# GpSimd makes the high halves of the even steps in the second attention's main pass

### What is the reference?

```python
def _L1_attn_ref(hidden_states, W_attn, b_attn, P_q, P_k, P_v, W_back, W_proj, b_proj):
    B, S, D, DC, H = (4, 512, 192, 96, 12)
    HD = DC // H
    b, s, _ = hidden_states.shape
    qkv = hidden_states @ W_attn + b_attn
    q, k, v = jnp.split(qkv, 3, axis=-1)
    q = q @ P_q
    k = k @ P_k
    v = v @ P_v
    ...
    scores = jnp.einsum('bhqd,bhkd->bhqk', qh, kh) / jnp.sqrt(jnp.float32(HD))
    causal = jnp.tril(jnp.ones((s, s), dtype=scores.dtype))
    scores = scores * causal + -10000.0 * (1.0 - causal)
    weights = jax.nn.softmax(scores, axis=-1)
    ctx = jnp.einsum('bhqk,bhkd->bhqd', weights, vh)
    ...
    return out
```

### What does the change do?

GpSimd makes the high half of the four even steps of every turn, by a multiplication with a one-column tile that holds 2^15 and is broadcast. ScalarE makes those of the odd steps alone, and VectorE none. The copies of the values are gone, and TensorE reads them where they lie.

```diff
-                vnow = c.sb("a1_vnow", [P, 2, 2, H, VW], BF16, s2)
-                copied = c.sem("a1c_copied")
+                lift = c.sb("a1_lift", [P, 1], F32, s2)
+                lifting = c.sem("a1c_lifting")
...
+                    @block.gpsimd
+                    def _(pool):
+                        pool.memset(lift[:], LIFT).then_inc(lifting, 1)
+                        pool.wait_ge(lifting, 1)
+                        for i in range(turns):
+                            for n in range(0, 8, 2):
+                                pool.wait_ge(raised[0], i * 4 + n // 2 + 1)
+                                if i or n >= 4:
+                                    pool.wait_ge(mixed[n % 4], i * 2 + n // 4)
+                                nc.gpsimd.tensor_tensor(
+                                    hl[:, n % 4, 0].rearrange("p h q -> p (h q)"),
+                                    e[:, n % 4].rearrange("p h q -> p (h q)"),
+                                    lift[:].to_broadcast([P, 3 * HG * P]), ALU.mult).then_inc(high[0], 1)
...
                             pe.wait_ge(lowered[n % 4], i * 2 + n // 4 + 1)
-                            if n % 4 == 0:
-                                pe.wait_ge(copied, i * 2 + n // 4 + 1)
...
-                                                vnow[:, n // 4, kt, h, :],
+                                                vp[:, 4 * i + 2 * (n // 4) + kt, h, :],
...
-                                if n % 4:
+                                if n % 2:
                                     act.wait_ge(raised[j], i * 4 + n // 2 + 1)
...
-                        def split_high(i, n):
-
-                            dve.wait_ge(raised[0], i * 4 + n // 2 + 1)
-                            dve.wait_ge(mixed[n % 4], i * 2 + n // 4)
-                            v.tensor_scalar(hl[:, n % 4, 0], e[:, n % 4], LIFT, None, ALU.mult).then_inc(high[0], 1)
-
                         def split_low(i, n):
-                            if n % 4:
-                                dve.wait_ge(high[1], i * 6 + 3 * (n // 4) + n % 4)
-                            else:
-                                dve.wait_ge(high[0], i * 2 + n // 4 + 1)
+                            dve.wait_ge(high[n % 2], i * 4 + n // 2 + 1)
...
                         def turn(i):
-                            for img in range(2):
-                                v.tensor_copy(vnow[:, img], vp[:, bass.ds(i * 4 + 2 * img, 2), :, :])\
-                                 .then_inc(copied, 1)
                             for n in range(8):
-                                if n % 4 == 0:
-                                    split_high(i, n)
                                 split_low(i, n)
```

### What does the profiler show before the change?

One profiled execution on the slowest core, in us unless ns is written; L12 is line 12 of the kernel. 1 busy time (PEld: TensorE's weight loads), 2 busy tenths in 40 slices (PEclk: granted clock), 3 DMA queues, 4 the chain that ended last, 5 costly groups with the idle time before them and its releaser, 6 DMA issues. The chain is left out here.

```text
span 1051.5 us, 19299 instructions
## 1 busy us (share of the span) xinstructions
PE 706.9 (67%) x6945; PEld 524.0 (50%) x6946; DVE 738.3 (70%) x1429; ACT 642.4 (61%) x1170; POOL 346.7 (33%) x261
## 2 busy tenths in 40 slices
PE   2975571442797313159998749676876688999984
PEld 1563230221565202149998725232544457899974
DVE  3187999998798889964544465686988986445442
ACT  1257956999676536345555339476994572666664
POOL 6620730000000000047776425293000201477763
PEclk9688555555788655579999969655556699999998
DMA  4013580000541008634343266274000862134332
GB/s 103 9 43 120 180 261 11 8 15 0 192 171 60 0 14 296 187 116 58 58 60 51 36 221 220 96 275 157 2 1 9 304 244 61 33 59 60 56 43 31
DMA packets 61591, 103.12 MB, mean 98 GB/s; under 512 B 9646, under 2 KB 43586, under 8 KB 61522
## 3 DMA queue, kind: packets, MB, share of 16 engines
q1 hardware_dynamic: 45138, 85.67, 24.2%
q0 software_dynamic: 16384, 16.53, 10.7%
HBM read 74.29 MB, written 27.87 MB: 97 GB/s over the span
## 5 line engine op out<-in xcount | busy, mean ns | idle before, releaser
L2029 PE MATMUL m_pu<-m_xgT,m_w 128*128 128x256 f16 (+1 forms) x1380 | 138.9, 260 | 2.7 <-DVE m_xgT L2152 2.6
L2048 PE MATMUL m_py<-m_w,m_hT 128*128 x1404 | 125.8, 247 | 2.7 <-issue 1.2
L2029 PEld LDWEIGHTS m_pu<-m_xgT,m_w 128*128 x1380 | 118.5, 99 | 16.7 <-DVE m_xgT L2152 3.4
L2048 PEld LDWEIGHTS m_py<-m_w,m_hT 128*128 128x128 f16 x1404 | 117.0, 98 | 4.3 <-issue 2.6
L2152 DVE COPY m_xgT<-m_px 128x768 f16<-128x768 f16 (+1 forms) x46 | 22.8, 496 | 114.9 <-PE m_px L1997 114.9
L2160 DVE SCALAR_TENSOR_TENSOR m_hT<-m_pu,m_unit,m_hT 128x512 f16<-128x512 f32 (+1 forms) x138 | 86.4, 663 | 22.8 <-ACT m_hT L2112 22.2
L2119 ACT ACTIVATE m_pu<-m_pu,m_b,m_unit 128x256 f32<-128x256 f32 (+1 forms) x138 | 63.7, 508 | 59.3 <-PE m_pu L2029 58.8
L973 ACT ACTIVATE a_ex<-a_v,a_nb 128x256 bf16<-128x256 f16 x192 | 94.3, 492 | 5.4 <-DVE a_nb L999 5.4
L810 PE MATMUL a_pp<-a_room 16*128 16x256 bf16 x240 | 56.1, 412 | 40.2 <-DVE a_v L987 31.9
L2112 ACT ACTIVATE m_hT<-m_pu,m_unit 128x512 f16<-128x512 f32 (+1 forms) x138 | 81.4, 634 | 0.0
L1963 POOL DMA_INDIRECT m_xg<-xn_d,m_token x70 | 69.8, 998 | 32.6 <-issue 20.3
(11 more groups left out here) (440 smaller groups left out, 1695.9 us busy)
## 6 DMA issues: line engine op xcount, KB each, us to landing
a_room<-in_m_w SPq DMA_DIRECT2D x8, 768.0 KB, 4.2
m_stage<-in_m_w SPq DMA_DIRECT2D x8, 768.0 KB, 5.3
hv_raw<-in_m_w SPq DMA_DIRECT2D x8, 768.0 KB, 6.3
w1h_d<-hv_parts SPq DMA_DIRECT2D x8, 768.0 KB, 4.0
m_w<-w1h_d SPq DMA_DIRECT2D x8, 768.0 KB, 8.1
a_room<-in_m_w SPq DMA_DIRECT2D x8, 576.0 KB, 4.0
m_stage<-in_m_w SPq DMA_DIRECT2D x8, 576.0 KB, 4.9
hv_raw<-in_m_w SPq DMA_DIRECT2D x8, 576.0 KB, 6.0
```

What stands on the lines that cost most here:

```text
L2029: last = nc.tensor.matmul(pu[:, u, q // 2, (q % 2) * w:(q % 2 + 1) * w], w1_bytes[:, bass.ds(e * (2 * W) + up_place(wpart, tail, q), 2 * P ...
L2048: last = nc.tensor.matmul(py[:, j * D:(j + 1) * D], hT[:, u, hpart, q * w + j * P:q * w + (j + 1) * P], w2_bytes[:, bass.ds(e * (2 * FC * ...
```

### How fast was the old version?

| what | us |
|---|---|
| median of three runs | 1041.11 |
| the profiled execution | 1053.25 |
| its span | 1051.5 |
| first exponential of the pass, start | 727.47 |
| last `take` of the pass, start of its last instruction | 798.89 |
| first low half of the second turn, start | 748.89 |
| first low half of the fourth turn, start | 783.83 |
| 728 to 800 us: PE, DVE, ACT, POOL busy | 54.18, 61.55, 63.74, 0.00 |
| `take`, by its three lines L3043, L3046, L3050 | 7.2, 3.5, 4.1 |
| the copies of the values, L3056 | 2.1 |

### Faster or slower?

The kernel now needs 0.92% more time.

The changed kernel takes 1052.86 us (median of four, 1052.00 to 1054.29), against 1040.8 us for the kernel before in the same set. The ratio is 1.0092, 95% interval 1.0059 to 1.0125: slower by 0.6 to 1.25%. That is 12 us between the medians and some 10 us by the ratio; the ratios of this document come with their own interval and need not be the quotient of the two medians.

The account below looks back on a forecast made before the run. VectorE was taken to set the pace, then a way into SBUF shared with GpSimd: low halves, multiplications and last take operations sum to 21.3 us a turn, 3.9 more; four turns add 15.5 us. Forecast 1056 us, range 1034 to 1063.

Parts of the forecast that it names:

- exclusion in SBUF: In the pass, low halves reading two SBUF tensors were expected to exclude GpSimd's multiplications; slower by over 0.5%: 0.73.
- one row: Kernel before: a 72-element VectorE operation took 1.54 us, its neighbour 0.33, ending with GpSimd's; read as a shared SBUF way.
- The price of a turn: Shared way per turn: 8 x 1.354 + 4 x 2.377 us plus about 1.0 us, 21.3 us, 3.9 more than before.
- a subtraction of two tensors of the same size: GpSimd's nearest row, 2.377 us, used as price of each of four multiplications: 9.5 us a turn.
- The eight low halves: VectorE's share of the shared way in a turn: 8 x 1.354 us.
- the four last operations of the `take`s: Last term of a turn on the shared way: about 1.0 us; the rest of the takes fits beside GpSimd.
- Two smaller readings: VectorE's takes put at 3.9 us a turn; VectorE sets the pace with 61.55 us in 72, ScalarE close behind.
- Four equal turns: Whole pass: the 3.9 us added to a turn counted for four turns, giving +15.5 us.
- The strongest way to the other side: Low halves and GpSimd overlap freely: 15.6 to 16.0 us a turn, kernel 1035 us; faster by over 0.5%: 0.22.

### Why was the prediction right, and what it sized wrong?

The change moved the high halves of the even steps to GpSimd and let TensorE read the values in place. In a turn of two images VectorE makes eight low halves (the exponential times 2^15, minus the high half; both inputs lie in SBUF) and four `take`s, each of which ends in a product of 96 elements, also with both inputs in SBUF. The forecast was 1056 us, slower by 15 us; measured were 1052.86 us, a ratio of 1.0092 (1.0059 to 1.0125). Its range, 1034 to 1063 us, held a gain as well as a loss, so that the time lies inside it says little; the direction and the mechanism are what the runs bear out.

**The main cause, as forecast: exclusion in SBUF.** The forecast said that VectorE's low halves, with two inputs in SBUF, and GpSimd's multiplications can't run at the same time. They don't. In the changed kernel GpSimd's multiplication takes 2.11 us at the least and up to 3.32, single low halves 3.26 instead of 1.35 us, and the 96-element operation at the end of a `take` 1.36 us in the median instead of 0.26. Each held instruction ends behind the one that held it: the 96-element operation 0.11 us behind, a low half 1.22 us, and a multiplication about 2 us, nearly its full length. Two runs settle it. With GpSimd filling tiles for 2.05 us instead of reading the exponential (the high half is left out), and all else as in the changed kernel, the kernel took 1037.98 us (ratio 0.9939 to the kernel before). With the multiplication kept and the low half made by a VectorE reduction of equal length that reads the exponential alone (the subtraction is left out), it took 1037.73 us (ratio 0.9933). In both the pass took 65 to 66 us, against 81.4 us with the exclusion and 71.7 us before the change. So the exclusion costs 16 us, of which the relief that the change gives to ScalarE and VectorE pays back 6. It does not hang on a tile that both engines read: beside the reduction both read the exponential and neither is held, and the 96-element operation reads other tiles than GpSimd and is held.

The Trainium skill ("SBUF — State Buffer", "Who interferes with whom") says that a VectorE instruction with two SBUF inputs contends with a GpSimd instruction that reads SBUF, not with one that only writes it, and that the one issued first has the shared pair for its whole instruction. The traces agree: 1354 ns for a low half beside fills, up to 3262 ns beside a multiplication issued before it, and 3.20 us instead of 2.11 for a multiplication issued during a low half.

**The evidence in the kernel before.** The forecast leaned on one row, a VectorE operation of 72 elements that took 1.54 us and ended with a GpSimd operation. The row by itself has no unheld counterpart, but the trace of the kernel with only the values read in place has one, as no GpSimd instruction runs at that moment there:

```profile
709.61 3.09 POOL L2396 TENSOR_TENSOR hv_parts<-hv_raw,hv_parts 128x1536 f16<-128x1536 f32 x1 [1.49 <-ACT hv_raw L2391]
...
713.74 0.20 DVE L2806 TENSOR_SCALAR a_neg<-a_neg 128x72 f32<-128x72 f32 x1
...
714.53 2.36 POOL L2396 TENSOR_TENSOR hv_parts<-hv_raw,hv_parts 128x1152 f16<-128x1152 f32 x1 [1.83 <-ACT hv_raw L2391]
714.65 2.42 DVE L2808 CAST a_parts<-a_neg 128x72 f16<-128x72 f32 x1
```

The same operation takes 0.20 us there, and 1.37 to 1.54 us in the five other traces, each time ending about 0.05 us behind a GpSimd operation. In the trace above it is a cast, 0.33 us long when nothing holds it, that meets GpSimd's operation and takes 2.42 us. So the row did show a hold, but of a VectorE operation with one tensor input. That one with two SBUF inputs is held in the same manner was a step from there, and the runs bore it out. It pays to look at small instructions for this: a hold of over a microsecond is plain on an instruction of 0.3 us.

**The price of a turn was too high.** The forecast was 21.3 us a turn, 3.9 us more than the 17.47 us before; the steady turns took 19.73 us, 2.26 more. Here a term of the sum was mis-sized, not the mechanism. GpSimd's multiplication was priced by a subtraction of two tensors of the same size, 2.377 us; it takes 2.11 us. Four times 0.27 us less is 1.1 us a turn. The eight low halves were priced at their mean duration of 1.354 us, but back to back they follow each other every 1.29 us (5.16 us for four), which is another 0.5 us. The trace of the kernel before has it already:

```profile
783.83 5.16 DVE L3034 SCALAR_TENSOR_TENSOR a_hl<-a_e,a_hl 128x1152 f16<-128x1152 f32 x4
```

With both corrected, 4 x 2.11 + 8 x 1.29 = 18.8 us, and 1.0 us are left to the 19.73 us of a turn. The forecast had 1.0 us there too, for the four last operations of the `take`s. That the two agree is chance: in the steady turns three of these four end with a multiplication, 0.1 us behind it, and what takes the time is the whole last `take` of the turn. From the end of the last multiplication at 782.98 us to the next turn's first low half at 784.21 us pass 1.23 us. Two smaller readings were off and moved nothing: the `take`s are 3.7 us a turn, not 3.9, and ScalarE was called close behind VectorE where it was the busier of the two (63.74 against 61.55 us, 728 to 800 us of the kernel before).

**Four equal turns were assumed.** They are not equal. The multiplications of steps 0 and 2 of a turn run in the turn before it, as the exponentials are ahead; so the first stretch carries six of them and costs 4.2 us more, and the last carries two and costs 1.05 us more. This shifts little: four times 2.26 us would be 9.0 us, and the pass lost 9.7. That it was not the 15.5 us of the forecast comes from the price of a turn.

**The strongest way to the other side was priced well.** If nothing were held, the forecast said, a turn takes 15.6 to 16.0 us and the kernel gains 6 us. The two runs without the exclusion had turns of 15.7 and 15.8 us and gained 0.6 and 0.7%, 6 to 7 us. The longer way over GpSimd, 2.1 us for a high half instead of 0.76 or 1.16, is in these turns. Its own cost was not measured apart; with the fills the low halves waited 0.9 us a turn for GpSimd, and the turn was still 1.8 us shorter than before the change.

**Reading the values in place has no share in the loss.** With that part alone the kernel took 1042.29 us, ratio 0.9978 (0.9947 to 1.0009), and TensorE's multiplications with the values 185 ns on average as against 184.

### What carries over to other kernels?

Before work goes to an idle GpSimd, list what VectorE does at the same time. Here each of its operations with two SBUF inputs added to GpSimd's reading instructions instead of running beside them, and the sum of both, not the longer of the two, was the bound to compare with the time of a turn before: 8.4 + 10.3 us a turn against 17.47 us. Where the two do not meet, the offload is a gain: with fills on GpSimd, or with a one-input reduction on VectorE, a turn took 15.7 or 15.8 us instead of 19.73. Both runs leave a part of the computation out, so a complete kernel with that gain has still to be found. Nor is one SBUF input enough by itself: the reduction was not held, but an operation on 72 elements with one tensor input was, 1.54 us instead of 0.20.

### What did the runs show beyond that?

A GpSimd multiplication of 1152 f32 elements by a broadcast column into f16 took 2.11 us, and its subtraction of an f16 from an f32 tensor of that size, also into f16, 2.377 us: 1.83 and 2.06 ns an element. The nearest instruction of another kind is off by 13% as a price.

The smallest instruction lost the most in proportion: the last operation of a `take`, 0.26 us long, was held for 1.1 us or more in eleven of 16 cases after the change, since it often comes when GpSimd has begun. In the run with one-input low halves it was still held in some cases and then took up to 1.04 us, and this cost almost nothing, as the turns of 15.8 us show beside 15.7 us without any hold.
